# Building the slot table of a mixture of experts with one-hot products on TensorE instead of scatters to DRAM

### Which function is being tuned?

```python
scores = jax.nn.softmax(xf @ gate_w.T, axis=-1)
topk_w, topk_idx = jax.lax.top_k(scores, K)              # K = 2, E = 8
topk_w = topk_w / (jnp.sum(topk_w, axis=-1, keepdims=True) + 1e-20)
combine = jnp.sum(jax.nn.one_hot(topk_idx, E) * topk_w[..., None], axis=1)
h1 = jnp.einsum('th,ehi->tei', xf, w1)
h3 = jnp.einsum('th,ehi->tei', xf, w3)
y = jnp.einsum('tei,te,eih->th', _silu(h1) * h3, combine, w2)
s1, s3 = xf @ sw1, xf @ sw3
shared = (_silu(s1) * s3) @ sw2
return y + shared
```

### What was edited?

The DRAM table, its preset and the 48 scatters go. VectorE now makes, for each of the two choices `s`, the one-hot rows `hot` (96 tokens x 24 groups x 128 row numbers) and the entries (96 x 24 x 43 tile numbers), one half holding the weight where the tile matches and the other the token number less that of the spare row. TensorE sums hot(transposed) x entry over the 48 groups into one PSUM bank, [128, 2 x 43], between the first phase and the second of L1. VectorE adds it to the preset `tab` and casts `tabi`, before it gates the pieces of L1. The expert tiles and the code of their gathers stay.

```diff
@@ gpsimd, at the start
+            pool.iota(rowno[:, :], pattern=[[1, P]], base=0, channel_multiplier=0)
@@ sync, at the start
-            sp.dma_start(slots.rearrange("(p t) a -> p (t a)", p=P), tab[:, :, :].rearrange("p t a -> p (t a)")).then_inc(s_slots, 16)
@@ gpsimd
-            pool.wait_ge(r_place, 1)
-            pool.wait_ge(s_slots, 16)
-            for g in range(NCH):
-                for s in range(2):
-                    pool.indirect_dma_start(
-                        out=slots, out_offset=bass.IndirectOffsetOnAxis(ap=dsti[:, s, g:g + 1], axis=0),
-                        in_=pk[:, s, g, :], in_offset=None).then_inc(r_sc, 16)
-
-            pool.wait_ge(r_sc, 16 * 2 * NCH)
-            pool.dma_start(tab[:, :, :].rearrange("p t a -> p (t a)"), slots.rearrange("(p t) a -> p (t a)", p=P)).then_inc(r_tab, 16)
-            pool.wait_ge(r_tab, 16)
-            pool.tensor_copy(tabi[:, :], tab[:, :, 0]).then_inc(r_idx, 1)
             pool.wait_ge(r_idx, 1)
@@ vector, weights_of_the_two
+                link(nv.tensor_copy(tf, tileno[:, :]))
+                link(nv.tensor_copy(rowf, rowno[:, :]))
@@ vector, places
-                    link(nv.tensor_copy(dsti[:, s, :], mx))
-                    link(nv.tensor_scalar(q4i, dsti[:, s, :], P.bit_length() - 1, None, ALU.logical_shift_right))
-                    link(nv.tensor_scalar(mx, mx, float(RTT), None, ALU.mult))
-                    link(nv.scalar_tensor_tensor(out=dsti[:, s, :], in0=q4i, scalar=-float(P * RTT - 1), in1=mx,
+                    link(nv.tensor_copy(q4i, mx))
+                    link(nv.tensor_scalar(q4i, q4i, P.bit_length() - 1, None, ALU.logical_shift_right))
+                    link(nv.tensor_copy(tile_of[s], q4i))
+                    link(nv.scalar_tensor_tensor(out=row_of[s], in0=tile_of[s], scalar=-float(P), in1=mx,
                                                  op0=ALU.mult, op1=ALU.add))
-                nv.memset(small[:, 7, :], 0.0).then_inc(r_place, 1)
+                    link(nv.scalar_tensor_tensor(out=dif[s], in0=pk[:, s, :, 0], scalar=-float(TOK), in1=row_of[s],
+                                                 op0=ALU.add, op1=ALU.subtract))
@@ vector
+            def one_hot(s):
+
+                def along(t, n):
+                    return t.unsqueeze(2).to_broadcast([CP, NCH, n])
+                ids, wts = (entry[s][:, v, :].rearrange("p (g t) -> p g t", g=NCH) for v in (1, 0))
+                for k in range(2):
+                    link(nv.tensor_tensor(hot[s][k].rearrange("p (g r) -> p g r", g=NCH // 2),
+                                          rowf.unsqueeze(1).to_broadcast([CP, NCH // 2, P]),
+                                          row_of[s][:, k * (NCH // 2):(k + 1) * (NCH // 2)].unsqueeze(2)
+                                          .to_broadcast([CP, NCH // 2, P]), ALU.is_equal))
+                link(nv.tensor_tensor(wts, tf.unsqueeze(1).to_broadcast([CP, NCH, RTT]), along(tile_of[s], RTT), ALU.is_equal))
+                link(nv.tensor_tensor(ids, wts, along(dif[s], RTT), ALU.mult))
+                nv.tensor_tensor(wts, wts, along(pk[:, s, :, 1], RTT), ALU.mult).then_inc(r_hot, 1)
+
+            def slot_table():
+
+                v.wait_ge(r_tps, 1)
+                link(nv.tensor_tensor(tab[:, :, 0], tab[:, :, 0], bank[6][:, RTT:2 * RTT], ALU.add))
+                link(nv.tensor_copy(tab[:, :, 1], bank[6][:, 0:RTT]))
+                nv.tensor_copy(tabi[:, :], tab[:, :, 0]).then_inc(r_idx, 1)
@@ vector, order of the work
             places()
+            one_hot(0)
+            one_hot(1)
             tables()
+            slot_table()
             for q in range(PH):
                 shared_gate(LGRP + 1, q, EE[q % 2])
             v.wait_ge(m_dtus, 16 * HALF * NCH)
-            v.wait_ge(r_tab, 16)
@@ tensor
-            for ph in range(3):
+            for q in range(PH):
+                piece_last(L1, 0, q)
+            pe.wait_ge(r_cp, 1)
+            for s in range(2):
+                pe.wait_ge(r_hot, s + 1)
+                for g in range(NCH):
+                    last = mm(bank[6][:, 0:2 * RTT], hot[s][g // (NCH // 2)][:, g % (NCH // 2) * P:(g % (NCH // 2) + 1) * P],
+                              entry[s][:, :, g * RTT:(g + 1) * RTT], start=(s == 0 and g == 0),
+                              stop=(s == 1 and g == NCH - 1))
+            last.then_inc(r_tps, 1)
+            for ph in range(1, 3):
                 for q in range(PH):
                     piece_last(L1, ph, q)
-            pe.wait_ge(r_cp, 1)
```

More of the change, by code:

```diff
@@ L58, in bass_metaformer_mamba_moe_kernel @@
     xrows = nc.dram_tensor("xrows", (TOK + P, C), fp32, kind="Internal").ap()
-    slots = nc.dram_tensor("slots", (P * RTT, 2), fp32, kind="Internal").ap()
     crows = nc.dram_tensor("crows", (2, NS, T), fp32, kind="Internal").ap()
@@ L188, in bass_metaformer_mamba_moe_kernel @@
         s_sp_passed = sem("sp_passed_its_wait")
-        s_zero, s_slots = sem("spare_rows_written"), sem("slots_preset")
+        s_zero = sem("spare_rows_written")
         s_x0, s_x = sem("x_of_image_0_loaded"), sem("x_loaded")
@@ L250, in bass_metaformer_mamba_moe_kernel @@
         r_done = sem("routed")
-        r_place = sem("r_places_known")
-        r_sc, r_tab, r_idx = sem("r_slots_scattered"), sem("r_slots_loaded"), sem("r_slot_tokens_cast")
+        r_hot, r_tps = sem("r_one_hot_made"), sem("r_slots_in_psum")
+        r_idx = sem("r_slot_tokens_cast")
         r_gix, r_aix = sem("r_gather_index"), sem("r_add_index")
@@ L282, in bass_metaformer_mamba_moe_kernel @@
         tileno = sb("tileno", [CP, RTT], i32)
+        rowno = sb("rowno", [CP, P], i32)
+        rowf = seq[0][0:CP, 0:P]
+        hot = [[sp4[0:CP, k * 1536:(k + 1) * 1536] for k in range(2)],
+               [u12[0:CP, :], zz[0:CP, :]]]
+        HOT_AT = ((1536, 2944), (0, 3072))
+        entry = [WS0[0:CP, a:a + 2 * d].rearrange("p (v d) -> p v d", v=2)[:, :, 0:NCH * RTT] for a, d in HOT_AT]
         small = WS0[0:CP, 1152:1152 + 8 * RTT].rearrange("p (a t) -> p a t", a=8)
@@ L1280, in _ @@
             til, end, base, one8 = (small[:, a, 0:E] for a in range(1, 5))
+            tf = small[:, 5, 0:RTT]
+            tile_of, row_of = ((small[:, a, E:E + NCH], small[:, a + 1, E:E + NCH]) for a in (1, 3))
+            dif = (small[:, 7, E:E + NCH], st[0:CP, 0, 0:NCH])
             def softmax_and_greater():
@@ L1361, in tables @@
+            def slot_table():
[3 more added lines that the diff above has]
+                nv.tensor_copy(tabi[:, :], tab[:, :, 0]).then_inc(r_idx, 1)
             def tables():
-                tf, et = small[:, 5, 0:RTT], small[:, 6, 0:RTT]
-                link(nv.tensor_copy(tf, tileno[:, :]))
-                c2 = cmp3[:, 0:RTT * E].rearrange("p (t e) -> p t e", e=E)
+                et = small[:, 6, 0:RTT]
+                c2 = cmp3[:, NCH * RTT:NCH * RTT + RTT * E].rearrange("p (t e) -> p t e", e=E)
```

### Where does the old version spend its time?

One profiled execution on the slowest core, in us unless ns is written; L12 is line 12 of the kernel. 1 busy time (PEld: TensorE's weight loads), 2 busy tenths in 40 slices (PEclk: granted clock), 3 DMA queues, 4 the chain that ended last, 5 costly groups with the idle time before them and its releaser, 6 DMA issues.

```text
span 2402.6 us, 30044 instructions
## 1 busy us (share of the span) xinstructions
PE 2109.4 (88%) x8076; PEld 1133.0 (47%) x8077; DVE 1282.5 (53%) x2021; ACT 1042.9 (43%) x2117; POOL 1263.3 (53%) x1181
## 2 busy tenths in 40 slices
PE   4576778889989899898868959999999999999995
PEld 3222334555555555455536724444444444444443
DVE  1499999999989999999983201111111111111112
ACT  2778877887778877887732100111111011111100
POOL 1499999998989999899871611111111111111110
PEclk9688789999989999999989989999999999999996
DMA  3456555555555456555635231313213413140116
GB/s 128 131 135 183 139 140 148 149 131 143 151 140 146 130 147 160 133 150 128 159 111 194 83 116 27 126 23 110 48 30 119 131 22 126 26 131 17 26 22 166
DMA packets 158600, 271.83 MB, mean 113 GB/s; under 512 B 18497, under 2 KB 105641, under 8 KB 155905
## 3 DMA queue, kind: packets, MB, share of 16 engines
q1 hardware_dynamic: 147264, 247.65, 36.2%
q0 software_dynamic: 11200, 22.63, 5.3%
HBM read 222.63 MB, written 51.79 MB: 114 GB/s over the span
## 4 chain that ended last, share of the span: by engine, by line
PE 50%; issue 12%; DVE 11%; ACT 10%; POOL 9%; DMA 5%; SPq 1%; POOLq 0%; DVEq 0%; ACTq 0%
PE pair L1795 21%; PE single L1807 12%; DVE WALL L1254 8%; PE pair L1552 5%; POOL WALL L700 4%; DMA u<-xrows,gix 3%; ACT WALL L978 2%; PE single L1470 2%; POOL slots L740 2%; PE pair L1644 2%; ACT L798 1%; PE pair L1558 1%; DVE pair L1237 1%; PE pair L1778 1%; DMA WALL<-yrows 1%
## 5 line engine op out<-in xcount | busy, mean ns | idle before, releaser
L700 POOL TENSOR_TENSOR WALL<-WALL 128x768 f32<-128x768 f32 x384 | 694.5, 1815 | 49.0 <-DVE WALL L1254 39.7
L1254 DVE TENSOR_TENSOR_SCAN WALL<-WALL,carry,pair 128x384 f32<-128x384 f32 x640 | 609.9, 992 | 0.0
L1795 PE MATMUL pair<-WALL,zz 128*128 x1376 | 599.7, 594 | 1.9 <-ACT zz L1078 1.0
L978 ACT ACTIVATE WALL<-WALL,AnR 128x384 f32<-128x384 f32 x768 | 425.1, 605 | 46.8 <-DVE WALL L1254 34.2
L773 POOL DMA_INDIRECT yrows<-sp,aix x43 | 68.2, 1586 | 692.3 <-ACT sp L1090 639.7
L1795 PEld LDWEIGHTS pair<-WALL,zz 128*128 128x128 f32 x1376 | 258.8, 191 | 312.1 <-issue 312.1
L1382 DVE SCALAR_TENSOR_TENSOR sp<-XA,tab,pair 128x512 f32<-128x512 f32 x86 | 64.3, 747 | 592.0 <-ACT XA L1084 592.0
L1552 PE MATMUL pair<-XA,WALL 128*128 128x288 f32 x1024 | 296.6, 441 | 48.0 <-ACT XA L906 40.5
L1807 PE MATMUL single<-WALL,sp 128*128 x688 | 303.1, 593 | 2.8 <-issue 1.7
L1084 ACT ACTIVATE XA<-pair 128x512 f32<-128x512 f32 x86 | 51.4, 597 | 579.3 <-PE pair L1795 579.3
L1552 PEld LDWEIGHTS pair<-XA,WALL 128*128 128x128 f32 x1024 | 204.8, 204 | 126.5 <-issue 41.5
(11 more groups left out here) (248 smaller groups left out, 2270.8 us busy)
## 6 DMA issues: line engine op xcount, KB each, us to landing
WALL<-dtd SPq DMA_DIRECT2D x384, 192.0 KB, 3.9
WALL<-in_L_ffn_w_dram SPq DMA_DIRECT2D x24, 2048.0 KB, 13.8
WALL<-wsd SPq DMA_DIRECT2D x144, 256.0 KB, 3.4
WALL<-crows SPq DMA_DIRECT2D x96, 192.0 KB, 4.2
dtd<-sp SPq DMA_DIRECT2D x96, 192.0 KB, 2.9
WALL<-wsd SPq DMA_DIRECT2D x16, 768.0 KB, 4.7
X<-in_x_dram SPq DMA_DIRECT2D x4, 1152.0 KB, 6.5
xrows<-rows SPq DMA_DIRECT2D x24, 192.0 KB, 2.9
```

The costliest lines, as they stand in the source:

```text
L700: pool.tensor_tensor(hC[m], hs[:, (NS * j + n) % HRING, :, :], Cs[k][:, n % NPH // 2, :].unsqueeze(1).to_broadcast([P, HALF, T]), ALU.mult ...
L978: a = nsc.activation(dA[(NS * j + n) % AHEAD][:, e, :], dtR[:, h * NQ + c + e, :], ACT.Exp, scale=AnR[:, c + e, h, q:q + 1])
L1254: scan = nv.tensor_tensor_scan(hs[:, m, e, :], dA[(NS * j + n) % AHEAD][:, e, :], dBu[e], init, ALU.mult, ALU.add)
L1795: last = mm(bank[2 * w + q][:, :], xT[k][:, r, :], WALL[:, ds(off + (w * RR * I + r * I + q * 512), 512)], start=(r == 0), stop=(r == RR - 1))
```

### What were the times without the change?

| what | value |
|---|---|
| median of 3 runs | 2403.93 us (2403.08 to 2404.92) |
| the profiled execution | 2404.29 us, its span 2402.6 us |
| mean granted TensorE clock | 0.933 of full speed |
| PE busy | 2109.4 us, 88% of the span |
| DVE, ACT, POOL busy | 53%, 43%, 53% |
| chain of waits: `POOL slots L740` | 2% of the span |
| chain of waits: `PE pair L1795` (expert up-projections) | 21% of the span |

### What was predicted before the run?

The prediction took the kernel to be bound by the slot table, where TensorE idles 23.32 us. Gains of 12.7 us at the first expert product and 1.9 us in the first up-projection, stated as 14.4, gave 2389.5 us, range 2385 to 2394.5.

### What happened to the run time?

The edit saved 0.61% of the run time.

The changed kernel takes 2389.61 us (median of 4 runs, 2388.22 to 2392.75) where the kernel before takes 2404.43 us in the runs beside it. The ratio is 0.9939 with a 95% interval of 0.9927 to 0.9951: 0.6% faster, 14.8 us. The prediction was 2389.5 us.

The account below looks back on a forecast made before the run.

Parts of the forecast that it names:

- The gap is what the change removes: Between last shared piece and first gather: TensorE's 23.32 us idle wait for the slot table goes, so the kernel ends earlier.
- VectorE's rows are ready in time: One-hot passes on VectorE: start near 1330, take 15 us, ready near 1345; TensorE comes at 1347.0 and should not wait.
- The prediction's way to a slower kernel: One-hot passes at double cost, TensorE waiting 13 us, products taking 24 us: 2413 us; chance of slower 0.02.
- The products take 10.6 us: On TensorE after the first eight of 16 pieces: 48 products, 96 instructions near 0.11 us each, 10.6 us.
- The row that priced them: Profile row for TensorE's products: eight instructions with 128-column weights and 96 columns take 1.03 us, near 0.11 each.
- The table's way to the gathers is hidden under the pieces that follow: After the products: table known near 1359, gathers run under the following pieces, which TensorE ends at 1390.6.
- The first up-projection gets 1.9 us back: First expert tile: up-projection took 15.87 us behind the gap, the second 14.00; about 1.9 us returns without the gap.
- The prediction's own terms, 12.7 and 1.9 us: First expert product near 1392.7 in place of 1405.39, 12.7 us; first up-projection about 1.9 us; stated together as 14.4 us.

### Why was the prediction right?

The main cause of the measured 14.8 us: TensorE no longer waits for the slot table. The kernel before had an idle time of 23.32 us between the last shared piece and the transposes of the first expert tile, since 48 scatters on GpSimd, the way back from DRAM and the cast outlasted the pieces; the changed kernel has 0.55 us there. Against these 22.8 us stand 10.7 us of one-hot products on TensorE itself. About 1.9 us more came back since TensorE's clock is granted in full when the first tile starts.

Point by point:

- *The gap is what the change removes.* Shown. With only 24 of the 48 scatters in the kernel before, and nothing else changed, the kernel took 2378.8 us and the gap was 0.70 us: half of the scatters, all of the gap. A scatter costs GpSimd 1.22 us from issue to issue, so 24 of them are 29 us, more than the gap of 23.3. The prediction took the gap as one wait. In the kernel before, the last scatter took 5.34 us to be seen landed and the table 4.25 us to be loaded, beside a load of 6 MB of expert weights; with half of the scatters, where both lay ahead of that load, they took 1.42 and 1.62 us. So some 6.5 of the 23.3 us were probably that load's; no run moved it alone.
- *VectorE's rows are ready in time, near 1345 against 1347.* They were ready at 1347.65 and TensorE came at 1349.68. The whole routing ran some 3 us later in that execution, but the margin was the forecast 2 us. All six 1,032-element passes took 1.23 us each (the estimate from rows of 344 and 1,536 elements was 1.25). The prediction's way to a slower kernel, passes at double their cost, did not occur.
- *The products take 10.6 us.* They delayed the next pieces by 10.68 us, 0.111 us an instruction. The row that priced them, 96 columns against 128-column weights at 0.11 us, was a good one, most likely since the weights are as wide in both. The page "TensorE: Matmul & The Clock Gate" of the Trainium skill, in its section "LDWEIGHTS (loading the stationary operand)", puts a weight load at P / 1.2 nanoseconds, with P the columns and whatever the rows: an estimate of 107 ns for 128 columns. The trace's 111 ns for 96 x 128 weights and only 86 moving columns agrees with it. That these products lie on the path was shown by leaving out 46 of the 48: the kernel took 2380.4 us, 9.2 us less by the medians and 10.6 us less in the traces, from the last shared group's start to the end.
- *The table's way to the gathers is hidden under the pieces that follow.* The gather left at 1362.60 and TensorE asked for its rows near 1394. With the same products behind all pieces, where nothing hides that way, the kernel took 2404.0 us, as slow as the kernel before. Not in the prediction was how dear the exposed way would have been: there the rows were used 9.2 us after the gather's issue, next to 6 MB of expert weights asked for 1.8 us before; with these held back it was 3.7 us and the kernel took 2399.8 us.
- *The first up-projection gets 1.9 us back.* It took 14.00 us, not 15.87. The granted clock of the first tile's stretch was 0.87 of 2.4 GHz behind the idle time of 23.3 us and 1.00 behind 0.55 us, and four transposes right behind the gap took 1.09 us instead of 0.63. The same page, in "What's actually happening", has two levels, 1.2 GHz idle and 2.4 GHz busy; 0.87 is then a mean over a stretch with some of each. The trace agrees: behind the gap of 23.3 us the weight loads of the first up-projection started 0.86 us apart until 1409 (1406.40, 1407.26, 1408.11) and 0.43 us apart from then on (1409.51, 1409.94).

The sum of the traces, from the start of the last group's up pieces to the end: 22.77 us of gap less 10.68 of products, plus 0.28 for the way from the transposes to the first product (2.05 to 1.77 us), plus 1.87 make 14.24 of the 14.40 us measured there; the medians have 14.8. Ahead of that point the changed kernel came 2.8 us later in its profiled execution. Of this 2.1 us were there at the end of the state-space part, which does the same work in both, and 1.2 us came in the last store of token rows, while the pieces of the second last shared group took back 0.6. In the traces of all eight kernels here GpSimd's last normalise lay between 1281.7 and 1287.3 us, at 1283.4 and 1284.1 in the two without products, so this is the spread between executions as far as one trace of each can tell.

The prediction's own terms, 12.7 and 1.9 us, add up to 14.6 and not to the 14.4 that it states, and its slower case, 13 us of waiting and 13.4 us more of products, to some 2416 us and not 2413. Neither slip bears on the outcome.

One other explanation was tried: that the gain came from taking the scatters' traffic away. With 48 scatters to unread tables put back beside the last shared groups the changed kernel took 2391.1 us, 1.5 us over its own 2389.6 and within the spread of its runs (2388.2 to 2392.8), so little if any of the 14.8 us is owed to the traffic. They wrote to neighbouring rows, which the old ones did not, and loaded the DMA engines more (0.57 busy against 0.30 in much the same stretch of the kernel before), so the test is on the safe side. Put back some 25 us earlier, among the last stores of token rows and the first expert's weights, they made it 2395.4 us. There one store took 11.71 instead of 9.60 us; of the 4.7 us by which that trace is later at the last shared group this is 2.1, and 1.9 lie ahead of the first scatter, where nothing was changed. How much of the 5.8 us is the scatters' stays open, and the old ones, which were lighter, were not tried in that place.

### What carries over to other kernels?

A chain on another engine costs only what outlasts the work beside it: read the one idle time it ends in, and note that shortening it by less than all of it can already give everything (24 scatters fewer, 26 us by the medians). The next gain here is therefore to be sought not in a faster table but in one that keeps off the full engine: the one-hot form pays 10.7 us on TensorE, while half of the scatters paid nothing. How to make the whole table so was not tried. When work moves onto the busy engine, put it early enough that the way from its result to the next consumer lies under other work; here the place of the same products was worth 14 us, of which 4 us were a load that then fell beside the gather.

### What did the hardware show that I had not expected?

- An indirect gather of 128 rows landed 3.3 us after its issue on quiet queues, and its rows were used 9.2 us after it behind a load of 6 MB issued by another engine. The Trainium skill's page "DMA: Bandwidth & Descriptors", section "Issuing engines are not separate DMA queues", says that DMAs of all issuing engines run on the same 16 DMA engines and interleave; with the load held back the rows were used after 3.7 us, which agrees.
- Scatters of 96 pairs of 8 bytes, issued 1.22 us apart into a stretch in which the DMA engines were already 0.97 busy, brought what they moved to 292 GB/s, where the runs without them have 341 and 353 at the same busy share. Some 26 us later, where fewer DMAs ran, 48 of them cost nothing that stands out of the spread (1.5 us between the medians).
- What a scatter of 96 pairs costs the DMA engines was not the same in two kernels. Spread over the table they landed after 2.4 us (median), the 768 KB weight loads beside them after 4.7 us, as they do without scatters (4.5 us), and the DMA engines were 0.30 busy. With neighbouring rows of two tables as targets and one source for all, the scatters took 6.3 us, the loads 7.9 us, and the engines were 0.57 busy. Which of these differences does it was not tried.
- What the clock took from the first tile's up-projection hardly depended on the length of the idle time ahead of it: 1.7 us behind 5.8 us (15.72 against 14.00), 2.3 behind 11.3, 1.9 behind 23.3, and none behind 0.55 us (one trace each).
